# Sums, tower weights, x stores and the first loads of a two-layer interaction kernel moved to other places

**Profile.** How to read it: one execution, slowest core, us unless ns; L and a number is a source line. 1 busy time by engine, 2 the same in 40 slices (tenths; PEclk the granted TensorE clock), 3 DMA queues, 4 the chain that set the end, 5 groups by cost and what they waited for, 6 DMA issues and landing times.

```text
span 2091.9 us, 33730 instructions
## 1 busy us (share of the span) xinstructions
PE 2003.9 (96%) x7256; PEld 1350.5 (65%) x7256; DVE 1968.2 (94%) x1818; ACT 1577.4 (75%) x2274; POOL 1932.4 (92%) x1036
## 2 busy tenths in 40 slices
PE   0399999999999999999999999999999999999999
PEld 0266666666666666666666666666666666666665
DVE  2399999999999999999999999999999999999996
ACT  1388778778777777877877877777787787778874
POOL 7399999999999999999999999999999999888882
PEclk9899999999999999999999999999999999999999
DMA  2577767777676676776767767677676776766660
GB/s 64 139 174 172 178 157 179 167 171 177 158 179 169 168 178 157 180 170 167 173 163 177 173 164 177 162 174 177 159 178 164 172 177 157 178 158 171 170 161 1
DMA packets 235824, 339.43 MB, mean 162 GB/s; under 512 B 46063, under 2 KB 79215, under 8 KB 235666
## 3 DMA queue, kind: packets, MB, share of 16 engines
q1 hardware_dynamic: 227602, 330.74, 64.5%
q0 software_dynamic: 8192, 8.40, 2.3%
HBM read 322.18 MB, written 16.78 MB: 162 GB/s over the span
## 4 chain that ended last, share of the span: by engine, by line
PE 82%; POOL 7%; issue 4%; DVE 3%; ACT 1%; DMA 1%; SPq 1%; DVEq 0%; ACTq 0%; POOLq 0%
PE out L667 18%; PE out L691 18%; PE out L682 17%; PE out L684 17%; PE out L698 9%; POOL low L307 3%; POOL emb L311 3%; PE out L673 1%; DVE full L540 1%; SPq L244 1%; ACT high L412 1%; DVE prod L525 1%; PE base L658 1%; DVE emb L573 1%; DVE full_ps L543 0%
## 5 line engine op out<-in xcount | busy, mean ns | idle before, releaser
L307 POOL TENSOR_TENSOR low<-full,high 128x1024 fp32r<-128x1024 f32 x640 | 1523.4, 2396 | 44.7 <-ACT high L412 36.6
L540 DVE TENSOR_TENSOR full<-hid,feat 128x1024 f32<-128x1024 f32 x640 | 768.0, 1217 | 6.3 <-ACT hid L428 1.8
L682 PE MATMUL out<-high,w_high 128*128 128x512 f32 x1792 | 761.7, 425 | 4.2 <-ACT high L412 4.2
L412 ACT ACTIVATE high<-full 128x1024 fp32r<-128x1024 f32 x640 | 664.9, 1048 | 115.6 <-DVE full L540 112.8
L684 PE MATMUL out<-high,w_low 128*128 128x512 f32 x1792 | 708.9, 396 | 0.0
L691 PE MATMUL out<-low,w_high 128*128 128x512 f32 x1792 | 619.7, 427 | 1.9 <-POOL low L307 1.8
L667 PE MATMUL out<-prod,w_sb 128*128 128x512 f32 x1024 | 484.3, 596 | 16.3 <-DVE prod L525 16.3
L691 PEld LDWEIGHTS out<-low,w_high 128*128 128x128 f32 x1792 | 334.2, 189 | 170.9 <-issue 60.1
L682 PEld LDWEIGHTS out<-high,w_high 128*128 128x128 f32 x1792 | 338.1, 189 | 111.2 <-issue 18.0
L684 PEld LDWEIGHTS out<-high,w_low 128*128 128x128 f32 x1792 | 337.3, 188 | 105.2 <-issue 30.6
L525 DVE TENSOR_TENSOR prod<-base,feat 128x1024 f32<-128x1024 f32 x256 | 310.9, 1215 | 52.2 <-ACT base L405 52.2
(11 more groups left out here) (79 smaller groups left out, 825.5 us busy)
## 6 DMA issues: line engine op xcount, KB each, us to landing
feat<-features_by_row SPq DMA_DIRECT2D x2304, 128.0 KB, 3.1
features_by_row<-turned_x SPq DMA_DIRECT2D x256, 64.0 KB
far_x<-features_by_row SPq DMA_DIRECT2D x128, 64.0 KB
emb<-in_tbl_dram,ids_now POOLq DMA_INDIRECT x224
full<-in_w_dram SPq DMA_DIRECT2D x1, 1024.0 KB, 7.2
emb<-in_tbl_dram,ids_sb POOLq DMA_INDIRECT x32
emb<-in_wt_dram SPq DMA_DIRECT2D x1, 512.0 KB, 5.8
w_sb<-in_w_fwd_dram SPq DMA_DIRECT2D x1, 256.0 KB
```

What stands on the lines that cost most here:

```text
L307: nc.gpsimd.tensor_tensor(low[:, j, :, :], full[:, BY_POOL.index(i), :, :], high[:, j, :, :].bitcast(fp32), op=ALU.subtract).then_inc(low_ ...
L412: nc.scalar.activation(high[:, j, :, :], src, ACT.Copy).then_inc(high_ready, 1)
L540: nc.vector.tensor_tensor(full[:, n, :, :], hidden, partners, op=ALU.mult).then_inc(full_ready, 1)
L682: nc.tensor.matmul(out1[par][:, :], w1_high[:, j, half, :], high[:, j, half, :], start=(i == 0 and half == 0), stop=False)
```

**Old kernel.**

| | before |
|---|---|
| time, median of 3 (lowest to highest) | 2093.15 us (2093.04 to 2093.45) |
| profiled execution: its time, its span | 2093.69 us, 2091.9 us |
| granted TensorE clock, mean | 0.996 |
| busy: TensorE, VectorE, GpSimd, ScalarE | 96%, 94%, 92%, 75% |
| DMA, mean over the span | 162 GB/s |

**Reference program.**

```python
e = stack([tbl_f[ids[:, f]] for f in 32 fields], axis=1)      # 1024 samples x 32 fields x 64
def layer(h, x0, W, b):                                      # h: 1024 x H x 64
    z = einsum('bhd,bmd->bhmd', h, x0).reshape(B, H * 32, 64)
    return relu(einsum('bcd,oc->bod', z, W) + b[None, :, None])
out0 = layer(e, e, W0, b0)                 # 128 rows out
direct1 = layer(out0[:, :64], e, W1, b1)   # 128 rows out
z = concatenate([out0[:, 64:], direct1], axis=1).sum(-1)      # 192 sums per sample
h = relu(concatenate([z, dense], axis=1) @ W_top1 + b_top1)   # 512
h = relu(h @ W_top2 + b_top2)                                 # 256
y = h @ W_top3                                                # 1
```

**Modification.**

1. The accumulators shrink from 8 x 512 columns to 512. The first step of a group overwrites them (a tensor_scalar), the others add, and VectorE folds each group's sums inside the loop: out0's in the group's last step, out1's in the first step of the next group. The clearing of the accumulators goes.
2. The tower weights, the dense inputs and the sums have buffers of their own; the loads are issued at the start, and the second layer's weights are split in high and low before the loop, not after it.
3. SyncE loads parts 0 and 1 of step 0, waits for the store of step 1, loads the far rows of both, then the other parts of step 0, and then step 1. Before, all of step 0 came first, then the store of step 1, all of step 1, and then the far rows.
4. ScalarE issues the x stores itself, in the loop between the rounding of pair 5 and relu0. Its loop body is four steps, not two.
5. The far rows of two steps alternate (a row of step t, the same row of t + 1) in the partitions of the load and of the weights, not 16 rows of one and 16 of the other.
6. VectorE waits for GpSimd's fill of the far stack with ones, behind the first gathers, ahead of its first work on the weights.

```diff
-        acc0 = sb("acc0", [P, G * N])
-        acc1 = sb("acc1", [P, G * N])
+        acc0 = sb("acc0", [P, N])
+        acc1 = sb("acc1", [P, N])
+        top_a = sb("top_a", [P, B])
...
+        wt2_low = sb("wt2_low", [P, J1 * J2 * P], fp32r)
...
+            sp.dma_start(wt2_sb[:, :], wt2.rearrange("p i j -> p (i j)")).then_inc(wt2_loaded, 16)
+            sp.dma_start(top_a[0:HID, :], dense).then_inc(top_loaded, 16)
+            sp.dma_start(wt1a_sb[:, :], wt1a).then_inc(top_loaded, 16)
+            sp.dma_start(wt1b_sb[:, :], wt1b).then_inc(top_loaded, 16)
...
                     src = bass.AP(scratch, (2 * slot * F + half * Q // 2) * N,
-                                  [[2 * F * N, 2], [N, Q // 2], [1, N]])
+                                  [[N, Q // 2], [2 * F * N, 2], [1, N]])
                     sp.dma_start(far_x[:, half, :], src).then_inc(far_loaded, 16)
...
-            for t in range(2):
-                store_x(t, t)
-                sp.wait_ge(x_stored, 32 * (t + 1))
-                for part in range(len(LOADS)):
-                    load_features(t, part)
+            sp.wait_ge(x_stored, 32)
+            load_features(0, 0)
+            load_features(0, 1)
+            sp.wait_ge(x_stored, 64)
             load_far(0)
-            store_x(2, 2)
-            sp.wait_ge(x_stored, 96)
-            store_x(3, 3)
+            for part in range(2, len(LOADS)):
+                load_features(0, part)
+            for part in range(len(LOADS)):
+                load_features(1, part)
             sp.wait_ge(base_ready, 1)
...
-                if not (known(t) and t >= T - 4):
-                    store_x(t + 4, s)
...
-            sp.wait_ge(staged, T)
-            sp.dma_start(top_a[0:HID, :], dense).then_inc(top_loaded, 16)
-            sp.dma_start(wt1a_sb, wt1a).then_inc(top_loaded, 16)
...
+            def store_x(t, slot):
+
+                wait(act, x_copied, t + 1)
+                wait(act, x_stored, 32 * t)
+                for copy in range(2):
+                    dst = bass.AP(scratch, (2 * slot + copy) * F * N, [[P, P], [1, P]])
+                    nc.scalar.dma_start(dst, turned_x[:, slot % 2, :]).then_inc(x_stored, 16)
...
-            act.wait_ge(w0_summed, 2)
-            nc.scalar.activation(w0_stack[:, :, :], w0_far_sb[:, 0, :, :], ACT.Copy).then_inc(w0_stack_rounded, 1)
+            act.wait_ge(wt2_loaded, 16)
+            nc.scalar.activation(wt2_high[:, :], wt2_sb[:, :], ACT.Copy).then_inc(wt2_rounded, 1)
...
             copy_x(0, 0)
+            store_x(0, 0)
             copy_x(1, 1)
+            store_x(1, 1)
             stage_block(2, 0)
             stage_block(3, 1)
-            copy_x(2, 0)
-            copy_x(3, 1)
+            copy_x(2, 2)
+            store_x(2, 2)
+            act.wait_ge(w0_summed, 2)
+            nc.scalar.activation(w0_stack[:, :, :], w0_far_sb[:, 0, :, :], ACT.Copy).then_inc(w0_stack_rounded, 1)
+            copy_x(3, 3)
+            copy_base(0, 0)
+            store_x(3, 3)
             stage_block(4, 0)
-            copy_base(0, 0)
             round_far(0)
             relu0(0)
             copy_base(1, 1)
...
                 if not (known(t) and t >= T - 4):
-                    copy_x(t + 4, par)
+                    copy_x(t + 4, s)
                 round_pair(t, 5)
+                if not (known(t) and t >= T - 4):
+                    store_x(t + 4, s)
                 if not (known(t) and t == T - 1):
                     relu0(t + 1)
...
-            def pool1(t, par):
+            def pool1(t, par, begins):
 
                 wait(dve, split_used, NSP * (t + 1))
+                if begins is not None:
+                    wait(dve, folded1, begins)
+                    nc.vector.tensor_scalar(acc1[:, :], out1[par][:, :], b1_minus[:, 0:1], b1_sum[:, 0:1],
+                                            op0=ALU.max, op1=ALU.add).then_inc(pooled1, 1)
+                    return
...
+            def fold1(g):
+                wait(dve, pooled1, BPG * (g + 1))
+                nc.vector.tensor_reduce(top_b[:, bass.ds(g * P, P)], over_dimensions(acc1, slice(0, P)),
+                                        axis=AX.X, op=ALU.add).then_inc(folded1, 1)
...
+            dve.wait_ge(ones_set, 1)
             dve.wait_ge(w0_loaded, 48)
...
                 product1(t, par, 0)
+                if c == BPG - 1:
+                    fold0(g)
...
                 if not (known(t) and t == 0):
-                    pool1(t - 1, 1 - par)
+                    pool1(t - 1, 1 - par, g if c == 1 else None)
                 product1(t, par, 4)
+                if c == 0 and not (known(t) and t == 0):
+                    fold1(g - 1)
...
-            fold(acc1, slice(0, P), top_b, 0, folded1)
-            fold(acc0, slice(HID, P), top_a, 0, folded0)
-            pool1(T - 1, 1)
-            dve.wait_ge(pooled1, T)
-            fold(acc1, slice(0, P), top_b, 1, folded1)
-            fold(acc0, slice(HID, P), top_a, 1, folded0)
-            dve.wait_ge(wt2_rounded, 1)
-            nc.vector.tensor_tensor(wt2_low, wt2_flat, wt2_high.bitcast(fp32), op=ALU.subtract)\
-                .then_inc(wt2_split, 1)
+            pool1(T - 1, 1, None)
+            fold1(G - 1)
...
-            rows = slice(F * r + F // 2 * block, F * r + F // 2 * (block + 1))
+            rows = slice(F * r + block, F * (r + 1), 2)
```

More of the change, by code:

```diff
@@ L88, in cin_tower_program @@
         low = sb("low", [P, NSP, 2, N], fp32r)
-        acc0 = sb("acc0", [P, G * N])
-        acc1 = sb("acc1", [P, G * N])
+        acc0 = sb("acc0", [P, N])
+        acc1 = sb("acc1", [P, N])
+        top_a = sb("top_a", [P, B])
+        top_b = sb("top_b", [P, B])
+        wt1a_sb = sb("wt1a_sb", [P, J1 * P])
+        wt1b_sb = sb("wt1b_sb", [P, J1 * P])
+        wt2_sb = sb("wt2_sb", [P, J1 * J2 * P])
+        wt2_high = sb("wt2_high", [P, J1 * J2 * P], fp32r)
+        wt2_low = sb("wt2_low", [P, J1 * J2 * P], fp32r)
         w0r_sb = prod0[:, 0, 0, :].rearrange("p (k m) -> p k m", m=P)
         w1_sb = full[:, 0:2, :, :].rearrange("p i a n -> p (i a n)").rearrange("p (k m) -> p k m", m=P)
[L96 to L102, removed]
         feat_flat = feat[:, :, :, :].rearrange("p a r n -> p (a r n)")
@@ L108, in cin_tower_program @@
         h1_low = low[:, :, :, :].rearrange("p s t n -> p (s t) n")
-        wt2_high = w1_high[:, :, :, :].rearrange("p s t m -> p (s t m)")[:, 0:J1 * J2 * P]
-        wt2_low = w1_low[:, :, :, :].rearrange("p s t m -> p (s t m)")[:, 0:J1 * J2 * P]
         out0 = ps("out0", [P, N])
@@ L137, in cin_tower_program @@
         ones_set = sem("ones_set")
-        acc_cleared = sem("acc_cleared")
-        acc_biased = sem("acc_biased")
         top_loaded = sem("top_loaded")
+        wt2_loaded = sem("wt2_loaded")
         staged = sem("staged")
@@ L291, in _ @@
             step(T - 3, 1)
-            sp.wait_ge(staged, T)
-            sp.dma_start(top_a[0:HID, :], dense).then_inc(top_loaded, 16)
-            sp.dma_start(wt1a_sb, wt1a).then_inc(top_loaded, 16)
-            sp.dma_start(wt1b_sb, wt1b).then_inc(top_loaded, 16)
-            sp.dma_start(wt2_sb, wt2).then_inc(top_loaded, 16)
             sp.wait_ge(top_act, 2 * J1 + 2 * J2 + 2)
@@ L387, in stage_block, with copy_x @@
                 nc.scalar.activation(stage[:, par, :, :], src, ACT.Copy).then_inc(staged, 1)
-            def copy_x(t, par):
+            def copy_x(t, slot):
+                par = slot % 2
                 wait(act, x_turned, t + 1)
@@ L461, in _, with step @@
             copy_base(1, 1)
-            def step(t, par):
+            def step(t, s):
+                par = s % 2
                 relu0_swapped(t, 0)
@@ L484, in step @@
                     copy_base(t + 2, par)
[L486 to L494, removed]
+            for t in range(4):
+                step(t, t)
+            with act.Fori(1, T // 4 - 2) as four:
+                for s in range(4):
+                    step(four * 4 + s, s)
+            for t in range(T - 8, T):
+                step(t, t % 4)
+            act.wait_ge(top_loaded, 16 * 6)
             act.wait_ge(split_used, NSP * T)
-            nc.scalar.activation(wt2_high, wt2_flat, ACT.Copy).then_inc(wt2_rounded, 1)
             for half in range(2):
@@ L551, in low_part, with pool0 @@
                                         op=ALU.subtract).then_inc(low_by_dve, 1)
-            def pool0(t):
+            def pool0(t, begins):
                 wait(dve, out0_ready, t + 1)
+                if begins is not None:
+                    wait(dve, folded0, begins)
+                    nc.vector.tensor_scalar(acc0[HID:P, :], out0[HID:P, :], 0.0, None, op0=ALU.max)\
+                        .then_inc(pooled0, 1)
+                    return
                 wait(dve, pooled0, t)
-                a = acc0[HID:P, bass.ds((t // BPG) * N, N)]
-                nc.vector.scalar_tensor_tensor(a, out0[HID:P, :], 0.0, a, op0=ALU.max, op1=ALU.add)\
-                    .then_inc(pooled0, 1)
@@ L560, in pool1 @@
```

(67 more changed lines are left out.)

**After the run.** Change in run time: -1.1%.

The changed kernel takes 2070.15 us (median of four runs, 2069.26 to 2070.38), the kernel before 2093.3 us on the same chip: ratio 0.9888, 95% interval 0.9871 to 0.9905. That is 23.15 us less.

The account below looks back on a forecast made before the run. TensorE was taken to bound the loop, leaving the gain at the start. From 2093.2 us, minus 17.5 (start), minus 0.5 (tail), plus 2 (stalls) gave 2077 us, range 2071 to 2086.

Parts of the forecast that it names:

- only the start can be won: Whole kernel: TensorE bounds the loop, 629.4 of 630 us busy, so nothing there can be won; the gain is at the start.
- 2 us for stalls: Loop: allowance of 2 us lost, against VectorE's folds, some 1.9 us a group, and ScalarE's DMA issues, about 1 us a step.
- the tail gains at most 0.5 us: Tail: TensorE is busy 33.2 of 36 us, so taking 11 us of folds off VectorE gives at most 0.5 us.
- the first group's gathers end where they ended, at about 49 us: Start, GpSimd: the next nine gathers, about 1.2 us each with issue, were counted from 49 us.
- the start after the gathers gains 16 to 19 us: Start: earlier second store and far load bring the first hidden row at 69 to 72 instead of 88.5 us; 17.5 us summed.
- GpSimd is free at about the same time as the far rows land: Start: far rows land at 61 to 62 us, and GpSimd finishes nine gathers of about 1.2 us after 49 then too.
- the layer 0 products may end last: Start: with the second layer's weight split ahead of them, these products may end last, giving hidden at 69 to 72 us.
- ScalarE's stores may starve GpSimd: Loop: stores delay ScalarE's relu and last rounding, GpSimd can't catch up, 128 steps lose 0.2 us each: 2101 us; slower, chance 0.06.

**Why the prediction was right and wrong.**

The main cause of the measured 23.15 us is the order of the first loads: with all else as changed and only that order put back, the kernel took 2084.81 instead of 2070.15 us, 14.7 us more. The far rows then waited behind 36 loads. In the kernel before, the new order alone brought 11.6 us. Beside it stand the gathers, which ended 4.7 us earlier, and the far rows' arrangement, 3.7 us.

- That only the start can be won, as the loop has TensorE busy 629.4 of 630 us: right. Both kernels keep TensorE busy through the loop. From the first layer 1 matmul to the first tower matmul the changed kernel took 1969.5 us against 1967.9, 1.7 us more. Half of it is the clock: the first four layer 0 records of step 0 took 3.21 us at 70.2, where those of the kernel before took 2.33 us at 94.1. The other 0.8 us goes with TensorE's idle time, which grew from 1.9 to 2.6 us in 1925 us of the loop; whether the folds or ScalarE's issues did it isn't shown. The prediction took 2 us for stalls.
- That the tail gains at most 0.5 us: the mechanism was right (TensorE is busy there and hardly waits for the folds), the size wrong: 32.0 to 30.6 us. One wait of 0.27 us for a fold went. With it, the 16 matmuls of the first tower layer take 13.7 us in place of 14.6, and the 48 of the second layer 10.9 in place of 11.4; why these matmuls are shorter isn't shown.
- That the first group's gathers end where they ended, at about 49 us: this step failed. It wasn't a term of the sum: the start was counted from the first store at 52.7 us as if nothing before it changed. The gathers ended 4.7 us earlier, since two gathers that took 3.71 and 2.84 us in the kernel before take 0.94 us now. With VectorE's clearing and weight work moved to a later stage in the kernel before, these were short as well and later gathers took 4.81, 2.38 and 2.62 us. Two things of VectorE's work there were taken away by the change, the clearing of the accumulators and a tensor_scalar over them, and its work on the weights was moved behind these gathers. The trace of the kernel before had the sign: its first 32 gathers had a mean of 1098 ns where the later 224 had 969.
- That the start after the gathers gains 16 to 19 us, 17.5 in the sum: nearly right, 19.2 us. It came out larger because nothing waited for the second store at all (it landed 3.2 us after its issue, where it took 5.6 behind 18 loads, and the far loads were issued at 51.1, straight behind the loads of parts 0 and 1), and because of a part that the prediction left out: the far rows' new arrangement. With the old arrangement alone put back the kernel took 2073.84 us, 3.7 us more, as the loads behind the far load then landed 3.9 us later. How the 1.7 us that it gained over the sum split between the two isn't shown.
- That GpSimd is free at about the same time as the far rows land, and that the layer 0 products may end last: near. The far rows landed at 55.98 us and GpSimd was free 2.7 us later, as its copy of the ids took 2.47 us beside VectorE's subtractions instead of 0.21; the far product starts when the ninth gather is over and ends last. With VectorE not waiting for GpSimd's fill of the far stack, so that its subtractions come earlier, the far product started 1.8 us earlier and the first relu only 0.6 us earlier, since the layer 0 products were then last.
- That ScalarE's stores may starve GpSimd, giving 2101 us: this didn't happen. GpSimd is as busy as before in the loop (614.7 us of 630 against 615.0). The stores there may rather have helped the start to pay, though no run moved them alone: in the kernel before with the new order of loads and SyncE's stores behind them, VectorE stood 5.3 us at 89 us, 4.5 us were lost after the first relu, and the time was 2081.58 us.

The sum by span: -4.7 (gathers) - 19.2 (to the first relu) + 1.7 (loop) - 1.5 (tail) = -23.7 us. The prediction had 0 - 17.5 + 2 - 0.5. The gathers are the largest miss: without their 4.7 us the time would have been about 2074.9 us, inside the range. They took the smaller misses to leave it, as the sum with the gathers alone put right gives 2072.3.

The effects of single parts don't add up to parts of the whole exactly: 14.7 us (order) and 3.7 us (arrangement) were each found with the other parts in place, and the order alone in the kernel before brought 11.6; the 4.7 us (gathers) is read from the two traces. In the changed kernel with clearings and a tensor_scalar put back among the gathers, gathers that landed 1.5 us later gave a time 1.8 us longer. A shorter wait uncovers the next, as the ids copy shows. That these three add up to 23.1 us is in part chance. No run isolates the folds inside the loop, the early tower weights or the stores on ScalarE.

**What to carry to other kernels.**

In a start-up stage, list for the first result which transfers stand ahead of each needed one in its queue, and put the small, late-used-but-long-chained one (here the far rows, with 5.8 us of work behind them) ahead of bulk that is needed later. Consider a queue of their own for stores whose landing releases loads; here that is argued and not shown. Look at the mean and the largest duration of identical instructions in a stage ahead of the one that you study: two gathers out of 32 that are three and four times as long as the rest are a sign that something holds them, and the timeline of the other engines says what to move in an experiment. Write a transfer's pattern so that its slowest dimension is a large one; here that was worth 3.7 us.

**What the runs showed of the hardware.**

- GpSimd's work is held by VectorE's in a way that depends on both instructions. Beside a tensor_scalar from SBUF to SBUF (128 x 3072, 1.76 us) a gather took 2.45 instead of 0.94 us. Beside one tensor_tensor subtraction of 128 x 1024 with two SBUF inputs (1.23 us) a gather took 1.35 us in the changed kernel and 1.37 to 1.50 in four others. All six gathers ended 0.81 to 0.82 us after VectorE's instruction. A copy of 128 x 32 ids beside seven subtractions of 128 x 256 (2.43 us in all) took 2.47 us instead of 0.21. The Trainium skill, "SBUF — State Buffer", section "SBUF: two separate sides", has both: VectorE and GpSimd share a pair of ports that one holds for a whole instruction, a VectorE instruction in a two-port mode keeps GpSimd from writing the descriptors of its transfers, and one with two SBUF inputs blocks only a GpSimd instruction that reads SBUF. By that rule, the traces agree on the tensor_scalar, the ids copy and the one subtraction, as a gather reads its ids from SBUF. They don't agree throughout: where the seven subtractions ran among the first gathers, right behind ScalarE's roundings, gathers beside them took at most 1.14 us, while one beside the same seven later and back to back took 2.38; and in the loop, with VectorE busy 98% of the time, mostly with tensor_tensor instructions of 128 x 1024, the 224 gathers have a mean of 971 ns. There the measurement decides, and what makes the difference stays open.
- A clearing of 128 x 3072 elements (2.62 us) held no gather three times, while gathers beside the second clearing of 128 x 4096 took 3.71 and 4.81 us in two kernels. The size isn't the reason: beside the first clearing of 128 x 4096 three gathers took 0.94 to 0.98 us in the kernel before with VectorE's work late. What differs too is what follows: two sums with two SBUF inputs stand straight behind the second clearing (both long gathers ended 0.5 us after them), where a pause of 0.7 us or more, or a tensor_scalar, stands behind the others. No run separates this.
- An earlier start doesn't bring the whole of its gain where it moves the fall of the clock. In both kernels TensorE sits idle for 4 us ahead of the first layer 1 matmul. In the kernel before, the layer 0 matmuls ended at 76.0 us, the granted clock was at 0.50 (1.2 of 2.4 GHz) from about 78 us on, 14 us before that matmul, and was 0.71 from 94 to 96 us. In the changed kernel it was still 1.00 from 60 to 66, where the far matmul ended at 63.9, then 0.55 from 66 to 68, 0.50 from 68 to 72 and 0.87 in the next 4 us. The windows of the kernel before, then of the changed one:

```profile
92.00:94.00 2.00, 1.99 (x5) 1.62 (x6) 2.00 (x3) 1.99 (x4) 2.00 (x1) 0.50 0.00 0
94.00:96.00 2.00, 2.00 (x6) 0.91 (x4) 2.00 (x3) 1.10 (x2) 1.83 (x3) 0.71 0.00 0
```

```profile
68.00:70.00 2.00, 1.88 (x5) 1.52 (x6) 2.00 (x3) 1.99 (x4) 1.95 (x1) 0.50 1.06 237
70.00:72.00 2.00, 2.00 (x4) 0.97 (x3) 2.00 (x3) 1.22 (x3) 1.83 (x3) 0.50 1.08 242
```

Counted from that matmul, the low clock lasted from 92.0 to about 95 us in one, and from 68.1 to about 73 us in the other. The second stretch is 1.8 us longer, and half of that at half speed is the 0.9 us that step 0 lost.
